# A mixture-of-experts stage of 64 experts: the second weight as the moving operand, the last 32 slots of four experts side by side

**Profile.** One profiled execution on the slowest core, in us unless ns is written; L12 is line 12 of the kernel. 1 busy time (PEld: TensorE's weight loads), 2 busy tenths in 40 slices (PEclk: granted clock), 3 DMA queues, 4 the chain that ended last, 5 costly groups with the idle time before them and its releaser, 6 DMA issues.

```text
span 1918.2 us, 35918 instructions
## 1 busy us (share of the span) xinstructions
PE 1886.4 (98%) x12384; PEld 1687.0 (88%) x12384; DVE 1046.8 (55%) x2262; ACT 829.4 (43%) x1661; POOL 934.1 (49%) x667
## 2 busy tenths in 40 slices
PE   7999999999999999999999999999999999999998
PEld 5788888888888887787778787999999999999998
DVE  7877777777777777766677768521212212121211
ACT  5666666665666664634544434212111112111111
POOL 4666666665666654036566666672222222222222
PEclk9999999999999999999999999999999999999999
DMA  6211111111111101320111110477777777787775
GB/s 224 66 37 38 34 36 34 36 36 34 42 45 34 36 31 46 100 67 21 44 45 45 44 32 3 143 254 251 262 263 249 265 254 263 250 275 251 263 266 159
DMA packets 104279, 233.83 MB, mean 122 GB/s; under 512 B 20676, under 2 KB 84891, under 8 KB 96032
## 3 DMA queue, kind: packets, MB, share of 16 engines
q1 hardware_dynamic: 79648, 220.48, 32.7%
q0 software_dynamic: 24576, 12.69, 4.4%
HBM read 194.56 MB, written 78.45 MB: 142 GB/s over the span
## 4 chain that ended last, share of the span: by engine, by line
PE 58%; DVE 1%; ACT 0%; issue 0%; POOLq 0%; POOL 0%; ACTq 0%; DVEq 0%
PE bank L1902 33%; PE bank L82 18%; PE bank L1179 4%; PE bank L2078 1%; PE bank L2041 1%; PE bank L1677 1%; DVE early L1556 0%; DVE b_h_low L1459 0%; ACT b_h_high L1356 0%; POOLq L2113 0%; ACT early L1362 0%; DVE b_stats L1593 0%; DVE b_swaT L1606 0%; DVE b_xT L1586 0%; DVE b_g L1543 0%
## 5 line engine op out<-in xcount | busy, mean ns | idle before, releaser
L1997 DVE TENSOR_TENSOR c_gT<-bank,c_sil 128x480 f32<-128x480 f32 x128 | 84.3, 658 | 534.2 <-PE bank L1902 526.6
L1877 POOL DMA_INDIRECT slots<-b_row,b_index x224 | 249.4, 1113 | 194.0 <-issue 113.7
L2018 POOL DMA_INDIRECT out_rows<-c_y,c_x x96 | 134.2, 1398 | 330.8 <-DMA out_rows<-c_y,c_x 208.5
L1902 PE MATMUL bank<-c_gT,c_w 128*128 128x160 f32 x1536 | 221.8, 301 | 0.0
L1902 PE MATMUL bank<-c_xT,early 128*128 128x160 f32 x1536 | 219.1, 300 | 0.6 <-ACT c_xT L1967 0.6
L1902 PE MATMUL bank<-c_xT,c_w 128*128 128x160 f32 x1536 | 219.2, 299 | 0.0
L1902 PEld LDWEIGHTS bank<-c_xT,early 128*128 128x128 f32 x1536 | 211.3, 190 | 0.7 <-issue 0.7
L1902 PEld LDWEIGHTS bank<-c_xT,c_w 128*128 128x128 f32 x1536 | 211.4, 190 | 0.0
L1902 PEld LDWEIGHTS bank<-c_gT,c_w 128*128 128x128 f32 x1536 | 210.6, 190 | 0.0
L1974 ACT ACTIVATE c_sil<-bank 128x480 f32<-128x480 f32 x128 | 73.0, 570 | 273.9 <-PE bank L1902 273.9
L467 POOL TENSOR_TENSOR last_row<-last_row,a_e 128x256 f32<-128x256 f32 x33 | 54.7, 1657 | 129.1 <-DVE a_e L723 127.5
(11 more groups left out here) (317 smaller groups left out, 4942.5 us busy)
## 6 DMA issues: line engine op xcount, KB each, us to landing
c_w<-in_e2T SPq DMA_DIRECT2D x64, 768.0 KB, 4.6
c_w<-in_e1T SPq DMA_DIRECT2D x32, 1536.0 KB
early<-in_e1T SPq DMA_DIRECT2D x31, 1536.0 KB
slots<-a_fill SPq DMA_DIRECT2D x16, 642.0 KB
c_x<-slots SPq DMA_DIRECT2D x48, 200.6 KB, 2.8
a_x_in<-in_x SPq DMA_DIRECT2D x32, 128.0 KB, 2.1
xT_tiles<-a_xT SPq DMA_DIRECT2D x32, 128.0 KB, 1.7
swaT_tiles<-a_swaT SPq DMA_DIRECT2D x32, 128.0 KB, 1.7
```

Of the source, the lines that this page charges most:

```text
L1877: pool.indirect_dma_start(out=T["slots"], out_offset=bass.IndirectOffsetOnAxis(ap=index[:, t, k:k + 1], axis=0), in_=row[:, t, :], in_offs ...
L1902: return nc.tensor.matmul(out, lhsT, rhs, start=first, stop=last, skip_group_check=True)
L1997: dve.tensor_tensor(flat(gT[p][:, g * H:(g + 1) * H, :]), psum[2 + 2 * g][:, 0:H * CAP], flat(sil[:, g * H:(g + 1) * H, :]), ALU.mult).the ...
L2018: pool.indirect_dma_start(out=T["out"], out_offset=bass.IndirectOffsetOnAxis(ap=token, axis=0), in_=y[q % 2][:, h, :], in_offset=None, bou ...
```

**Starting point.**

- median of 3 runs: 1918.41 us (1917.34 to 1919.14)
- the profiled execution's own time: 1919.95 us
- its span: 1918.2 us
- TensorE busy: 1886.4 us (98%)
- weight loads busy: 1687.0 us (88%)
- VectorE, ScalarE, GpSimd busy: 1046.8, 829.4, 934.1 us
- granted clock of TensorE over the span: 0.995 of full speed
- from 1300 to 1400 us: TensorE busy, instructions: 100.00 us, 763
- the same stretch: VectorE, ScalarE, GpSimd busy: 21.04, 19.37, 27.93 us
- the same stretch: DMA engines' busy share, moved: 0.78, 259 GB/s

**Task.**

```python
# 64 experts, top 8 of them per token, at most 160 slots each, FFN = 768
buf = zeros((64, 160, 256)).at[se, rank].set(x[st], mode='drop')
h = einsum("ech,efh->ecf", buf, expert_w1)            # 160 x 1536 per expert
x1, x2 = split(h, 2, axis=-1)
out = einsum("ecf,ehf->ech", x1 * silu(x2), expert_w2)  # 160 x 256 per expert
y = where(valid, out[se, clip(rank, 0, 159)] * sw, 0)
combined = zeros((4096, 256)).at[st].add(y)
x = x + gb * (shared_out + combined)
```

**Modification.** In the expert stage, down is split by slots. The first 128 slots of an expert now use the gated activations as the stationary operand and the second weight as the moving one, 256 columns wide, in three products of high and low parts (`mm_split`): 18 matmuls per expert, and the result has slots on the partitions, so nothing is turned back. For this ScalarE writes the high part of each second weight and of the gated rows, and VectorE the low part. The other 32 slots of four experts are multiplied together once per four experts (`down_rest`), as f32 products of 32 stationary and 256 moving columns, each expert's result at its own 32 partitions of one bank. Rows, gated activations, results and second weights get eight buffers each, the first weight keeps two. The second half of an expert's up now runs in the next expert's step, ahead of the first half of that one's up. Each expert's two scatter-adds carry 128 and 32 rows. The weights of the first experts are loaded in whole, at the end of the token stage; the late scatters of rows into the slots (levels 2 to 7) wait for given steps of TensorE's up and all come before the first scatter-add. The buffers in SBUF of all stages are placed so that the large ones start at equal positions modulo 256 bytes. In the diff, runs of removed lines that the kernel above shows are left out.

```diff
...
+def to_line(nc, where, name, used):
+    over = used % LINE
+    if over:
+        where.enter_context(nc.sbuf_tensor(name, [P, (LINE - over) // 4], F32))
...
     mod, ident = buf["mod"], buf["ident"]
-    w1 = [buf["early"][:, 0:DC * 2 * FFN].rearrange("p (k f) -> p k f", k=DC), sb("w1_1", [P, DC, 2 * FFN])]
-    w2 = [sb(f"w2_{p}", [P, FC, D]) for p in range(2)]
-    x = [first_rows(buf)] + [sb(f"x{q}", [HALF, 2, ROW])[:] for q in range(1, 4)]
-    xT = [sb(f"xT{p}", [P, DC, CAP]) for p in range(2)]
+    w1 = [sb(f"w1_{p}", [P, DC, 2 * FFN]) for p in range(2)]
+    w2_first = sb("w2_0", [P, FC, D])
+    xT_first = sb("xT0", [P, DC, CAP])
+    x = [sb(f"x{q}", [P, ROW]) for q in range(RING)]
+    x_rest = [sb(f"x_rest{p}", [P, ROW]) for p in range(2)]
+    to_line(nc, ctx, "c_line", FIRST)
+    xT = [xT_first, sb("xT1", [P, DC, CAP])]
+    early = [buf["early"][:, p * FC * D:(p + 1) * FC * D].rearrange("p (k d) -> p k d", k=FC) for p in range(2)]
+    w2 = [w2_first[:]] + early + [sb(f"w2_{q}", [P, FC, D])[:] for q in range(3, RING)]
+    w2s = [split(f"w2s{p}", [P, FC, D]) for p in range(2)]
     sil = sb("sil", [P, FC, CAP])
-    gT = [sb(f"gT{p}", [P, FC, CAP]) for p in range(2)]
-    yT = sb("yT", [P, DC, CAP])
-    y = [sb(f"y{p}", [HALF, 2, D]) for p in range(2)]
+    gT = [sb(f"gT{q}", [P, FC, CAP]) for q in range(RING)]
+    gTs = [split(f"gTs{p}", [P, FC, P]) for p in range(2)]
+    y = [sb(f"y{q}", [P, D]) for q in range(RING)]
+    y_rest = [sb(f"y_rest{p}", [P, D]) for p in range(2)]
+    token_rest = [sb(f"token_rest{q}", [REST, 2]) for q in range(RING)]
...
+    def first_weights(sp):
+        sp.wait_ge(B("lin_mm"), 4 * CHUNKS)
+        for n in range(2):
+            load_w1(sp, n, n)
+        load_w2(sp, 0, 0)
     def sync(sp):
...
+        def load_rest(n, q):
+            sp.dma_start(x_rest[q // QUAD][quarter(q % QUAD), :], slot_rows(T, n, P, REST))\
+              .then_inc(S(f"rest_in{q}"), 16)
+        def step(n, q, i):
+            first = isinstance(n, int) and n < RING
+            if first:
                 sp.wait_ge(B(f"level{n}"), 16 * TPC)
                 if n >= HELD:
                     sp.wait_ge(B(f"held{n}"), 16 * TPC)
...
+                load_rest(n, q)
+            elif q % QUAD == 0:
+                sp.wait_ge(S("y_rest"), quad_of(q, i) - 1)
+                for j in range(QUAD):
+                    load_rest(n + j, q + j)
+            wait_past(sp, S("added"), (n - RING + 1) * 32)
+            sp.dma_start(x[q][:], slot_rows(T, n, 0, P)).then_inc(S(f"x_in{q}"), 16)
+            sp.dma_start(token_rest[q][:], slot_rows(T, n, P, REST)[:, D + E - 1:ROW]).then_inc(S(f"token_in{q}"), 16)
+            if not first or n >= 2:
+                sp.wait_ge(S("h_mm"), (n - 1) * 4)
+                load_w1(sp, n, q % 2)
+            if not first or n >= 1:
+                if not first:
+                    wait_past(sp, S("rest_mm"), quad_of(q, i) - 1)
+                load_w2(sp, n, q)
+            if isinstance(n, int) and n == 1:
+                sp.wait_ge(B("base"), 2 * CHUNKS)
+                out_rows = T["out"][0:TOKENS, :].rearrange("(c t p) d -> p (c t) d", p=P, t=TPC)
+                sp.dma_start(out_rows[:, TOKENS // P - TPC:TOKENS // P, :], last_base(buf)).then_inc(S("base_out"), 16)
         of_all = 16 * TPC * TOPK * (CHUNKS // 2 - 1)
         sp.wait_ge(B("row_out0"), of_all)
         sp.wait_ge(B("row_out1"), of_all + 16 * TPC * HELD)
-        sp.wait_ge(B("om_mm"), DC * CHUNKS)
-        step(0, 0, 1, 1)
         sp.wait_ge(B("gT_low"), CHUNKS * FC)
...
+        experts(sp, step)
         sp.wait_ge(S("added"), E * 32)
     def scalar(act):
...
+        def silu(n, g):
+            act.wait_ge(S("h_mm"), 4 * n + 2 * g + 1)
+            wait_past(act, S("gT"), 2 * n - 1 + g)
+            act.activation(flat(sil[:, g * H:(g + 1) * H, :]), psum[1 + 2 * g][:, 0:H * CAP], ACT.Silu)\
+               .then_inc(S("sil"), 1)
+        def g_high(n, q, g):
+            act.wait_ge(S("gT"), 2 * n + g + 1)
+            wait_past(act, S("y_mm"), n - 1)
+            act.copy(gTs[q % 2][0][:, g * H:(g + 1) * H, :], gT[q][:, g * H:(g + 1) * H, 0:P]).then_inc(S("g_high"), 1)
+        def step(n, q, i):
             p = q % 2
             act.wait_ge(S("xT_mm"), n + 1)
             wait_past(act, S("h_mm"), (n - 1) * 4)
-            act.copy(flat(xT[p][:]), psum[0][:, 0:DC * CAP]).then_inc(S("xT"), 1)
+            by_block = psum[0][:, 0:2 * DC * P].rearrange("p (s k t) -> p s k t", s=2, k=DC)
+            act.copy(xT[p][:, :, 0:P], by_block[:, 0])
+            act.copy(xT[p][:, :, P:CAP], by_block[:, 1, :, quarter(q % QUAD)]).then_inc(S("xT"), 1)
             if not isinstance(n, int) or n >= 1:
...
+                silu(n - 1, 1)
+                g_high(n - 1, (q - 1) % RING, 1)
+            silu(n, 0)
+            act.wait_ge(S(f"w2_in{q}"), (i + 1) * 16)
+            wait_past(act, S("y_mm"), n - 1)
+            act.copy(flat(w2s[p][0][:]), flat(w2[q])).then_inc(S("w2_high"), 1)
+            g_high(n, q, 0)
         experts(act, step)
-        y_cols(E - 1)
+        silu(E - 1, 1)
+        g_high(E - 1, RING - 1, 1)
     def vector(dve):
+        def low(out, raw, high):
+            return dve.tensor_tensor(out, raw, high.bitcast(F32), ALU.subtract)
+        def product(n, q, i, g):
+            dve.wait_ge(S("sil"), 2 * n + g + 1)
+            dve.wait_ge(S("h_mm"), 4 * n + 2 * g + 2)
+            if g == 0 and (not isinstance(n, int) or n >= RING):
+                dve.wait_ge(S("rest_mm"), quad_of(q, i) - 1)
+            dve.tensor_tensor(flat(gT[q][:, g * H:(g + 1) * H, :]), psum[2 + 2 * g][:, 0:H * CAP],
+                              flat(sil[:, g * H:(g + 1) * H, :]), ALU.mult).then_inc(S("gT"), 1)
+        def g_low(n, q, g):
+            part = slice(g * H, (g + 1) * H)
+            dve.wait_ge(S("g_high"), 2 * n + g + 1)
+            low(gTs[q % 2][1][:, part, :], gT[q][:, part, 0:P], gTs[q % 2][0][:, part, :]).then_inc(S("g_low"), 1)
         def y_rows(n, q):
...
+            dve.wait_ge(S("y_mm"), n + 1)
+            dve.scalar_tensor_tensor(out=y[q][:], in0=psum[Y_BANK[q % 2]][:, 0:D],
+                                     scalar=x[q][:, bass.ds(D + n, 1)], in1=mod[:, 5, :],
+                                     op0=ALU.mult, op1=ALU.mult).then_inc(S("y"), 1)
+        def rest_rows(n, p, group, js):
+            dve.wait_ge(S("rest_mm"), group + 1)
+            for j in js:
+                ins = dve.scalar_tensor_tensor(out=y_rest[p][quarter(j), :], in0=psum[Y_REST_BANK][quarter(j), 0:D],
+                                               scalar=x_rest[p][quarter(j), bass.ds(D + n + j, 1)],
+                                               in1=mod[quarter(j), 5, :], op0=ALU.mult, op1=ALU.mult)
+            ins.then_inc(S("y_rest"), 1)
+        def step(n, q, i):
+            static = isinstance(n, int)
+            if not static or n >= 2:
+                y_rows(n - 2, (q - 2) % RING)
+            if q % QUAD == 1 and (not static or n > QUAD):
+                rest_rows(n - QUAD - 1, (q // QUAD + 1) % 2, quad_of(q, i) - 1, range(QUAD))
+            if static and n == E - 1:
+                rest_rows(E - QUAD, 1, QUADS - 1, range(0, 2))
+            if not static or n >= 1:
+                before = (i, q - 1) if q else (i - 1, RING - 1)
+                product(n - 1, before[1], before[0], 1)
+                g_low(n - 1, before[1], 1)
+            product(n, q, i, 0)
+            g_low(n, q, 0)
+            dve.wait_ge(S("w2_high"), n + 1)
+            low(flat(w2s[q % 2][1][:]), flat(w2[q]), flat(w2s[q % 2][0][:])).then_inc(S("w2_low"), 1)
         experts(dve, step)
-        y_rows(E - 1, 3)
+        y_rows(E - 2, RING - 2)
+        product(E - 1, RING - 1, E // RING - 1, 1)
+        g_low(E - 1, RING - 1, 1)
+        y_rows(E - 1, RING - 1)
+        rest_rows(E - QUAD, 1, QUADS, range(2, QUAD))
     def gpsimd(pool):
         last_row = pool.to_reg(TOKENS + CAP - 1)
-        def step(n, q, rows_in, weights_in):
-
-            if q == 0 and not isinstance(n, int):
+        def add(rows, token):
+            pool.indirect_dma_start(
+                out=T["out"], out_offset=bass.IndirectOffsetOnAxis(ap=token, axis=0),
+                in_=rows, in_offset=None, bounds_check=last_row, oob_is_err=True,
+                compute_op=ALU.add).then_inc(S("added"), 16)
+        def step(n, q, i):
+            if q % QUAD == 0 and not isinstance(n, int):
                 wait_apart(pool, S("added"), n * 32, S("passed_pool"))
                 pool.drain()
             else:
                 wait_past(pool, S("added"), n * 32)
...
+            p, j = q // QUAD, q % QUAD
+            wait_apart(pool, S("y_rest"), groups_of(n) if isinstance(n, int) else quad_of(q, i) + 1, S("passed_pool"))
+            wait_apart(pool, S("y"), n + 1, S("passed_pool"))
+            add(y[q][:], x[q][:, D + E:ROW].bitcast(U32))
```

(167 more changed lines are left out.)

158 lines of the change are left out of this document (17 added, 141 removed).

**Outcome.** The edit cost 2.0% of the run time.

The kernel after takes 1958.29 us (median of 8 runs, 1945.59 to 1961.16) against 1919.06 us (8 runs) before: a ratio of 1.0199, with a 95% interval of 1.0179 to 1.0219. The range of the prediction ended at 1912 us.

What follows compares the result with a forecast made beforehand. It took TensorE's own pace to bound the expert stage, 10.54 us per expert; a period of 9.6 us saves 60 us over 64 experts, with 10 us set against it: 1869 us, range 1850 to 1912 us.

Steps and rivals of the forecast that it cites:

- TensorE's sum: Expert stage on TensorE: 6.55 + 2.1 + 0.25 + 0.7 = 9.6 us per expert, 60 us less over 64.
- the rests: Down of the last 32 slots, 48 f32 instructions per four experts: fourfold overlap, 0.055 us each, 0.7 us per expert.
- the adds took about a period already: GpSimd's scatter-adds: a 7.85 us wait for the one before, then two issues of 1.4 us, beside weight loads.
- the strongest way to a slower kernel: Scatter of 128 rows lands later, chain takes 11 us per expert, eight buffers fill, loads wait: about 1950 us; slower 0.10.
- late rows at experts 2 and 7 to 9: TensorE waits there for rows whose slot scatters now wait for TensorE; 10 us, with the last group of rests.
- Copies on ScalarE and VectorE: In the expert stage they grow to about half of the period and stay hidden.

**Why the prediction was wrong.**

The main cause is the serial chain of scatter-adds to the output. Two slots can belong to one token, so an expert's adds wait until the last expert's have landed; beside the weight loads this took 10.83 us per expert, while TensorE needed 9.66 (measured where the chain was taken out). With plain stores in place of the adds and no wait between experts, the kernel took 1877.94 us; with the adds it takes 1958.29.

**TensorE's sum was right.** The prediction put it at 9.6 us per expert, and it measured 9.66 without the chain. Its least certain term was the rests, the last 32 slots of four experts: it expected their products, each on its own 32 partitions, to overlap fourfold. They did, to a factor of 3.9: 48 instructions in 2.72 us, where one after the other, at the 0.22 us each that the prediction estimated, would make 10.6. The last rests, multiplied for two experts at a time, took 2.78 us for 24 instructions (from 1923.88 us, clock 1.00), as long as 48 took for four experts (2.80 us): two side by side gained half of what four did.

**The step that failed is that the stage would run at TensorE's sum.** The prediction saw that the adds took about a period already, 1.4 + 1.4 + 7.85 us, on DMA engines 0.78 busy. That is 10.65 us, above the 9.6 it forecast for the stage, and yet its sum has no term for it. It named a chain of 11 us per expert and 1950 us as the strongest way to a slower kernel, but gave a slower kernel a chance of 0.10. That case came true. In the kernel before, the adds came every 10.41 us per expert beside the loads, under TensorE's period of 10.54. That left 0.13 us to gain, whatever TensorE saves: 64 x 0.13 = 8 us as an estimate, not 60. The sign was that GpSimd waited for its own earlier DMA and, from 1300 to 1900 us, never for VectorE's rows: it had next to no slack. A run with faster adds shows the other side: with small packets in the kernel before, GpSimd waits 371.5 us for VectorE and the time stays at 1919.49 us. The chain kept up there, and cost nothing.

**Why slower and not just the same.** Counted from the issue of the adds, most of it is the start. The first add went out at 1296.77 us and not at 1250.76, and the fifth expert's 41.8 us later than before. From there to the 58th expert's the chain lost 18.6 us more, at 10.76 us per expert against 10.41. The last six then took 23.6 us less, since the loads had ended: 41.8 + 18.6 - 23.6 is 36.8 us at the last add, and the spans differ by 37.4. What made the chain 0.35 us slower per expert was not separated. The late start has two parts. The rests of four experts are multiplied together, so no add can go before them: even with the adds moved ahead of the slot scatters the first went out at 1282.09 us. The rest is that all slot scatters now come first. At the other end, TensorE's last matmuls, the second part of the last rests, end at 1926.7 us (1923.88 + 2.78), and the adds of the last five experts are issued from 1926.11 us on, 5.5 us apart. Against the run without the chain TensorE ends 57.7 us later and the span goes on for 28.9 us behind it instead of 7.9: 57.7 + 21 is the 79 us between the two spans (1955.6 and 1876.8). What an earlier start would give back is open: issuing the first add 14.7 us earlier gained nothing, as the scatters behind it made TensorE wait 16 us for the rows of two experts, and the fifth expert's add went out no sooner.

**Why an add takes so long to land.** With the loads cut to 128 bytes per partition it landed after 3.1 us, and after 7.7 in the kernel after. Each landing lets SyncE's queue issue the next rows and 2.3 MB of weights, within 2 us (an add landed at 1507.96 us, the four issues began from 1508.13 to 1509.75), just as GpSimd issues the next adds. The kernel before did this too: its loads of rows waited for adds 56 times from 1300 to 1900 us, 489.5 us in all. The eight buffers of the kernel after did not part them. In a run where the weights were loaded ahead of the rows, by TensorE's progress, the loads came in bursts: an add beside one was followed by the next after 7.97 us, an add in a pause after 3.94 (that kernel took 2176.85 us; TensorE waited 188.4 us for rows in it, 1300 to 2100 us). With the same bytes in packets of 1.5 KB rather than 12 and 6, it landed after 6.1 us and the kernel took 1889.86 us. The fall is a third of the 4.6 us that the loads cost, so the size of the packets is not the whole of it. How a DMA engine shares its time between the weights' packets and the adds', no run here shows. Nor does one separate the packets' size from the times at which the loads set out, which moved with it.

**The waits that were foreseen.** 10 us were set aside for late rows at experts 2 and 7 to 9. TensorE waited 0.2 us for rows near expert 2 and 3.8 us once after 1300 us. The estimate was harmless and beside the point. TensorE's 48 us of waits for the first weights, which look like late loads, come from the chain. They fell to 4.6 us where it was taken out, with the loads in full; and in the kernel after the loads waited for TensorE 1.5 us in all, and 436.2 us behind the landing of adds. Copies on ScalarE and VectorE stayed hidden, as expected (VectorE busy 185.67 of 400 us).

**What to carry to other kernels.**

Before pricing work saved on the engine that binds, ask of every other serial chain what its period is today: one that waits only for itself has next to no slack, and caps the gain at the difference of the two periods, here 0.13 us of 0.94. Eight buffers did not help behind a chain that was too slow; they filled, and the loads behind them in the same queue were held too (436.2 us of waits for adds from 1300 to 1900 us). Ask as well when such a chain can start: work done for four experts at once delays the first of them (here by 31 us, 1250.76 to 1282.09, even with the adds moved ahead). A small transfer that the next step waits for is best kept out of the time of the large ones (an add landed after 3.1 us beside light loads and 7.7 us beside full ones), and the large ones can be cut into smaller packets if the DMA engines have the share to spare: they went from 0.78 busy to 0.91. That gave 68 us here, and nothing in the kernel before, where the chain did not bind.

**What the runs showed of the hardware.**

- The same pair of scatter-adds, 128 and 32 rows of 1 KB, came round every 5.5 us without loads beside it and every 10.8 us with 2.3 MB of them.
- With packets of 1.5 KB in place of 12 and 6 KB the DMA engines' busy share was 0.91 at 281 GB/s, against 0.78 at 280 GB/s with large packets and plain stores. An add landed after 6.1 us instead of the 7.7 of the kernel after.
- Rows of 160.5 KB issued right behind 2.3 MB of weights in the same queue landed after 7.5 us (weights first) and 7.3 us (small packets). In the kernel after, where the queue had waited for an add before them, they landed after 2.3 us.
- Four f32 products of 32 stationary and 256 moving columns, each to its own 32 partitions of one bank, started every 0.057 us: 3.9 times as fast as one after the other would at 0.22 us each, an estimate from the pace of products of 160 columns in the kernel before. With two experts instead of four, 24 of them took 2.78 us, 0.116 us each.
